# Routed experts: gate/up in 15 column chunks of up to 128, down products in one burst per tile

**Trace summary.** How to read it: one execution, slowest core, us unless ns; L and a number is a source line. 1 busy time by engine, 2 the same in 40 slices (tenths; PEclk the granted TensorE clock), 3 DMA queues, 4 the chain that set the end, 5 groups by cost and what they waited for, 6 DMA issues and landing times.

```text
span 1666.3 us, 44818 instructions
## 1 busy us (share of the span) xinstructions
PE 1546.8 (93%) x13246; PEld 1356.6 (81%) x13247; DVE 1048.8 (63%) x3396; ACT 923.1 (55%) x2053; POOL 612.2 (37%) x1077
## 2 busy tenths in 40 slices
PE   4898999999999999999999869999999999999998
PEld 3676767777777777777777769999999999999998
DVE  4877888888888888888888733343333433334333
ACT  3777777778777777777777722222222222222222
POOL 1333344444444444433333313333233332332333
PEclk9999999999999999999999989999999999999999
DMA  2234311111111111111000066877778777777785
GB/s 71 67 114 128 94 52 61 61 61 63 61 53 59 61 61 61 40 27 28 27 25 27 20 220 171 245 227 231 236 224 249 224 234 237 225 232 229 217 257 140
DMA packets 144597, 213.34 MB, mean 128 GB/s; under 512 B 15170, under 2 KB 101564, under 8 KB 144572
## 3 DMA queue, kind: packets, MB, share of 16 engines
q1 hardware_dynamic: 120028, 195.19, 35.4%
q0 software_dynamic: 24544, 17.84, 6.6%
HBM read 172.83 MB, written 40.15 MB: 128 GB/s over the span
## 4 chain that ended last, share of the span: by engine, by line
PE 65%; ACT 20%; issue 8%; DMA 4%; DVE 2%; POOL 0%; SPq 0%; POOLq 0%; DVEq 0%; ACTq 0%
PE bank L944 58%; ACT probsT L509 5%; ACT L556 4%; ACT L572 4%; DMA routed_rows<-row,rows 3%; ACT probs L504 3%; PE bank L972 2%; PE bank L987 2%; PE bank L1033 1%; PE bank L992 1%; ACT exp_logits L538 1%; PE bank L1139 1%; ACT hiddenT L497 1%; ACT xT L518 1%; ACT table_cue L572 1%
## 5 line engine op out<-in xcount | busy, mean ns | idle before, releaser
L898 DVE TENSOR_TENSOR hidden_unit<-bank,silu_unit 118x512 f32<-118x512 f32 x284 | 196.3, 691 | 418.2 <-ACT silu_unit L608 417.3
L944 PE MATMUL bank<-x_high,w_units 128*118 128x256 f32 x2272 | 440.1, 291 | 1.7 <-DMA w_units<-split_units 1.7
L608 ACT ACTIVATE silu_unit<-bank 118x512 f32<-118x512 f32 x284 | 169.5, 597 | 441.5 <-PE bank L944 441.5
L476 POOL DMA_INDIRECT out_rows<-weighted,rows_in x142 | 221.5, 1560 | 467.8 <-DMA out_rows<-weighted,rows_in 244.9
L944 PEld LDWEIGHTS bank<-x_high,w_units 128*118 128x118 f32 x2272 | 338.7, 181 | 2.1 <-DMA w_units<-split_units 2.1
L944 PE MATMUL bank<-x_low,w_units 128*118 128x256 f32 x1136 | 320.0, 282 | 0.0
L944 PE MATMUL bank<-down_experts,hidden_unit 118*128 x2272 | 299.4, 275 | 0.0
L944 PEld LDWEIGHTS bank<-down_experts,hidden_unit 118*128 118x128 f32 x2272 | 278.1, 191 | 0.0
L944 PE MATMUL bank<-up_shared,xnT 128*128 128x236 f32 x1024 | 251.4, 368 | 4.5 <-DVE hidden L768 4.3
L944 PEld LDWEIGHTS bank<-x_low,w_units 128*118 128x118 f32 x1136 | 204.4, 180 | 0.0
L944 PEld LDWEIGHTS bank<-up_shared,xnT 128*128 128x128 f32 x1024 | 178.0, 194 | 10.3 <-DVE hidden L768 5.3
(11 more groups left out here) (119 smaller groups left out, 2219.9 us busy)
## 6 DMA issues: line engine op xcount, KB each, us to landing
w_units<-split_units SPq DMA_DIRECT2D x284, 472.0 KB, 4.9
split_units<-split_out SPq DMA_DIRECT2D x32, 472.0 KB, 2.7
rows_in<-routed_rows SPq DMA_DIRECT2D x71, 130.0 KB, 2.2
raw_up<-in_up_units SPq DMA_DIRECT2D x8, 944.0 KB
x_in<-in_x SPq DMA_DIRECT2D x64, 64.0 KB
x_again<-in_x SPq DMA_DIRECT2D x64, 64.0 KB
out_rows<-out_tile SPq DMA_DIRECT2D x64, 64.0 KB
ctx_in<-in_ctx SPq DMA_DIRECT2D x64, 60.0 KB
```

The source lines that it names most:

```text
L476: pool.indirect_dma_start(out[:, :], bass.IndirectOffsetOnAxis(rows_in[slot][:, half, AT_TOKEN:].bitcast(I32), 0), weighted[n][half][:], N ...
L608: act.activation(silu_unit[u % 2][:], unit_banks[u % 2][0][0:CHUNK, :], ACT.Silu).then_inc(s["unit_silu"], 1)
L898: dve.tensor_tensor(hidden_unit[u][:], unit_banks[u % 2][1][0:CHUNK, :], silu_unit[u % 2][:], ALU.mult)\
L944: return pe.matmul(o_, l_, r_, start=start, stop=stop)
```

**Starting point.**

| what | value |
|---|---|
| time, median of 3 | 1672.63 us (1667.87 to 1674.18) |
| profiled execution | 1668.17 us, span 1666.3 us |
| PE busy | 1546.8 us (93%) |
| DVE, ACT, POOL busy | 1048.8 (63%), 923.1 (55%), 612.2 us (37%) |
| PE busy, 1100 to 1600 us | 100.00 us of each 100 us, 867 or 868 instructions |
| w_units loads (routed weights) | x284, 472.0 KB each, 4.9 us to landing |
| split into high (ACT) and low (POOL) | x32, 588 and 1207 ns at the median |

**Computes.**

```python
x = x + attention(layernorm(x), ctx_1024, ...)
h = layernorm(x)                                  # [64, 128, 128]

def _swiglu(x, gate_up, down):                    # gate_up [1876, 128], down [128, 938]
    h = jnp.einsum('bsd,fd->bsf', x, gate_up)
    g, u = jnp.split(h, 2, axis=-1)
    return jnp.einsum('bsi,di->bsd', jax.nn.silu(g) * u, down)

out = _swiglu(h, shared_gate_up, shared_down)
probs = softmax(h @ gate_weight.T)                # 8 experts
top_p, sel = top_k(probs, 2)
cw = weights of the two picked experts, scaled to a sum of 1, zero elsewhere
for e in range(8):
    out = out + cw[..., e:e + 1] * _swiglu(h, experts_gate_up[e], experts_down[e])
return x + out
```

**Patch.** The inner width is cut into seven chunks of 128 columns and one of 42. Units 0 to 2 hold two chunks of gate and of up; unit 3 holds one chunk of gate, one of up, and a mixed chunk of 106 columns with the last 42 columns of up at 0 and those of gate at 64. A tile so has 15 gate/up chunks of three matmuls instead of 16. All 16 down matmuls (32 passes) of a tile run in one burst in the next tile, behind its units 0 and 1. The banks of PSUM are dealt out anew (unit 0 has its own pair, units 1 and 2 share one, unit 3 has its own), and hidden_unit is doubled by tile, silu_unit is one for each unit. Weights in DRAM and in the loads are wider: 1024 columns for units 0 to 2, 874 for unit 3, where it was 944 for each.

```diff
--- before.py
+++ after.py
@@ -60,7 +60,12 @@
 SHAPE_CONSTS = [P, IN_GROUP, P, EXPERTS, EXPERTS, TILES_B, TAIL * ROW, 1]
 SMALL_WEIGHTS = [D, D, D, D, EXPERTS, 1, 1]
 UNITS = 4
-UNIT = 2 * CHUNK
+UNIT = 2 * P
+WHOLE = 2 * UNITS - 1
+LEFT = INNER - WHOLE * P
+GATE_AT = 64
+MIXED = GATE_AT + LEFT
+LOADED = (4 * UNIT, 4 * UNIT, 4 * UNIT, 2 * UNIT + 2 * P + MIXED)
 SPLITS = EXPERTS * UNITS
 SPLIT_AT = 12
 ORDER = (2, 3, 0, 1)
@@ -112,16 +117,15 @@
         with ExitStack() as attending:
             raw_up = attending.enter_context(nc.sbuf_tensor("raw_up", [D, SPLITS * 2 * UNIT], F32))
         w_units = [sb(f"w_units{n}", [D, UNITS * 4 * UNIT], F32R) for n in range(2)]
-        hidden_unit = [sb(f"hidden_unit{u}", [CHUNK, 2 * TILE]) for u in range(UNITS)]
+        hidden_unit = [[sb(f"hidden_unit{n}_{u}", [P, 2 * TILE]) for u in range(UNITS)] for n in range(2)]
         x_high = [sb(f"x_high{n}", [D, TILE], F32R) for n in range(2)]
         x_low = [sb(f"x_low{n}", [D, TILE], F32R) for n in range(2)]
-        silu_unit = [sb(f"silu_unit{n}", [CHUNK, 2 * TILE]) for n in range(2)]
+        silu_unit = [sb(f"silu_unit{u}", [P, 2 * TILE]) for u in range(UNITS)]
         rows_in = [sb(f"rows_in{slot}", [P, 2, ROW]) for slot in range(SLOTS)]
         weighted = [[sb(f"weighted{n}_{half}", [P, D]) for half in range(2)] for n in range(2)]
-        sb("rest_of_raw", [P, SPLITS * 2 * UNIT - 2 * UNITS * 4 * UNIT - UNITS * 2 * TILE - 4 * TILE - 4 * TILE - SLOTS * 2 * ROW - 4 * D])
         split_out = sb("split_out", [D, 4 * UNIT], F32R)
         probs, probsT = sb("probs", [P, HEADS, KEYS]), sb("probsT", [KEYS, HEADS, P])
-        down_experts = sb("down_experts", [CHUNK, EXPERTS * DOWN])
+        down_experts = sb("down_experts", [P, EXPERTS * DOWN])
 
 
         x_in, ctx_in = sb("x_in", [P, D]), sb("ctx_in", [KEYS, D])
@@ -191,8 +195,8 @@
         b_y = bank[7]
         b_router = bank[5]
         hidT_a = (bank[6], bank[4], bank[6], bank[5])
-        unit_banks = ((bank[0], bank[1]), (bank[2], bank[3]))
-        y_banks = (bank[4], bank[5])
+        unit_banks = ((bank[2], bank[3]), (bank[4], bank[5]), (bank[4], bank[5]), (bank[0], bank[1]))
+        UNIT_FREED = (1 - UNITS, 3 - UNITS, 2, 0)
         b_rows = bank[6]
 
         s = {name: sem(name) for name in (
@@ -245,7 +249,7 @@
             load_x_again(0, True)
             load_x(1)
             load_ctx(1)
-            sp.wait_ge(s["padded"], 2)
+            sp.wait_ge(s["padded"], 1)
             for n in range(2):
                 sp.dma_start(up_shared[:, n * PADDED:n * PADDED + INNER], t["up_shared"][:, n * INNER:(n + 1) * INNER])\
                   .then_inc(s["shared_loaded"], 16)
@@ -261,11 +265,11 @@
                 sp.dma_start(raw_up[:, bass.ds(e * UNITS * 2 * UNIT, UNITS * 2 * UNIT)].rearrange("p (u c) -> p u c", c=2 * UNIT),
                              t["up_units"][bass.ds(e, 1), :, :, :].rearrange("e u p c -> p (e u) c"))\
                   .then_inc(s["experts_loaded"], 16)
-                sp.dma_start(down_experts[:, bass.ds(e * DOWN, (CHUNKS - 1) * D)].rearrange("k (c d) -> k c d", d=D),
-                             t["down_experts"][bass.ds(e, 1), 0:whole, :].rearrange("e (c k) d -> k (e c) d", k=CHUNK))\
+                sp.dma_start(down_experts[:, bass.ds(e * DOWN, WHOLE * D)].rearrange("k (c d) -> k c d", d=D),
+                             t["down_experts"][bass.ds(e, 1), 0:WHOLE * P, :].rearrange("e (c k) d -> k (e c) d", k=P))\
                   .then_inc(s["experts_loaded"], 16)
-                sp.dma_start(down_experts[0:LAST, bass.ds(e * DOWN + (CHUNKS - 1) * D, D)],
-                             t["down_experts"][bass.ds(e, 1), whole:, :].rearrange("e k d -> (e k) d"))\
+                sp.dma_start(down_experts[0:LEFT, bass.ds(e * DOWN + WHOLE * D, D)],
+                             t["down_experts"][bass.ds(e, 1), WHOLE * P:, :].rearrange("e k d -> (e k) d"))\
                   .then_inc(s["experts_loaded"], 16)
 
             def store_split(i):
@@ -341,8 +345,8 @@
                 for u in units:
                     if not first:
                         sp.wait_ge(s["unit_done"], UNITS * (tile - 2) + (u + 1))
-                    sp.dma_start(w_units[n][:, u * 4 * UNIT:(u + 1) * 4 * UNIT].bitcast(F32),
-                                 split_units[bass.ds(expert * (UNITS * P) + u * P, P), :]).then_inc(s[f"unit_loaded{n}_{u}"], 16)
+                    sp.dma_start(w_units[n][:, u * 4 * UNIT:u * 4 * UNIT + LOADED[u]].bitcast(F32),
+                                 split_units[bass.ds(expert * (UNITS * P) + u * P, P), 0:LOADED[u]]).then_inc(s[f"unit_loaded{n}_{u}"], 16)
 
             def tile_loads(k, j, units_left=True, rows_left=True):
 
@@ -605,7 +609,12 @@
 
             def unit_silu(tile, u):
                 act.wait_ge(s["unit_done"], UNITS * tile + (u + 1))
-                act.activation(silu_unit[u % 2][:], unit_banks[u % 2][0][0:CHUNK, :], ACT.Silu).then_inc(s["unit_silu"], 1)
+                gates = unit_banks[u][0]
+                if u < UNITS - 1:
+                    act.activation(silu_unit[u][:], gates[:], ACT.Silu).then_inc(s["unit_silu"], 1)
+                else:
+                    act.activation(silu_unit[u][:, 0:TILE], gates[:, 0:TILE], ACT.Silu)
+                    act.activation(silu_unit[u][0:LEFT, TILE:], gates[GATE_AT:MIXED, TILE:], ACT.Silu).then_inc(s["unit_silu"], 1)
 
             def rowsT_high(tile, n):
                 act.wait_ge(s["rowsT_done"], tile + 1)
@@ -836,7 +845,6 @@
             for n in range(2):
                 dve.memset(up_shared[:, n * PADDED + INNER:(n + 1) * PADDED], 0.0)
             dve.memset(down_shared[:, (CHUNKS - 1) * D:], 0.0).then_inc(s["padded"], 1)
-            dve.memset(down_experts[:].rearrange("p (e c) -> p e c", c=DOWN)[:, :, (CHUNKS - 1) * D:], 0.0).then_inc(s["padded"], 1)
             dve.wait_ge(s["consts_loaded"], 16 * N_CONSTS)
             dve.tensor_copy(before[:], before32).then_inc(s["bf16_ready"], 1)
             dve.tensor_copy(next_row[:], first_row).then_inc(s["bf16_ready"], 1)
@@ -893,10 +901,15 @@
 
             shared_out(BATCHES - 1)
 
-            def unit_product(tile, u):
+            def unit_product(tile, n, u):
                 dve.wait_ge(s["unit_silu"], UNITS * tile + (u + 1))
-                dve.tensor_tensor(hidden_unit[u][:], unit_banks[u % 2][1][0:CHUNK, :], silu_unit[u % 2][:], ALU.mult)\
-                   .then_inc(s["unit_product"], 1)
+                gates, ups = unit_banks[u]
+                if u < UNITS - 1:
+                    dve.tensor_tensor(hidden_unit[n][u][:], ups[:], silu_unit[u][:], ALU.mult).then_inc(s["unit_product"], 1)
+                else:
+                    dve.tensor_tensor(hidden_unit[n][u][:, 0:TILE], ups[:, 0:TILE], silu_unit[u][:, 0:TILE], ALU.mult)
+                    dve.tensor_tensor(hidden_unit[n][u][0:LEFT, TILE:], gates[0:LEFT, TILE:], silu_unit[u][0:LEFT, TILE:],
+                                      ALU.mult).then_inc(s["unit_product"], 1)
 
             def rowsT_low(tile, n):
                 dve.wait_ge(s["x_high_ready"], tile + 1)
@@ -907,7 +920,7 @@
                 if not early:
                     dve.wait_ge(s["added"], 32 * (tile - 1))
                 for half in range(2):
-                    dve.tensor_scalar(weighted[n][half][:], y_banks[half][:, 0:D],
+                    dve.tensor_scalar(weighted[n][half][:], b_y[:, half * D:(half + 1) * D],
                                       rows_in[slot][:, half, AT_WEIGHT:AT_WEIGHT + 1], None, ALU.mult)\
                        .then_inc(s["y_tile_read"], 1)
 
@@ -915,14 +928,14 @@
 
                 tile, n = k * SLOTS + (j + AHEAD), (j + AHEAD) % 2
                 static = isinstance(tile, int)
-                unit_product(tile, 0)
-                unit_product(tile, 1)
+                unit_product(tile, n, 0)
+                unit_product(tile, n, 1)
                 if not (static and tile == 0):
                     weighted_of(tile - 1, 1 - n, (j + AHEAD - 1) % SLOTS, static and tile <= 2)
                 if not last:
                     rowsT_low(tile + 1, 1 - n)
-                unit_product(tile, 2)
-                unit_product(tile, 3)
+                unit_product(tile, n, 2)
+                unit_product(tile, n, 3)
 
             rowsT_low(0, 0)
             for j in range(1, SLOTS):
@@ -1144,32 +1157,34 @@
                 pe.wait_ge(s[f"unit_loaded{n}_{u}"], 16 * loads)
                 if u == 0:
                     pe.wait_ge(s["x_low_ready"], tile + 1)
-                if not (isinstance(tile, int) and tile == 0 and u < 2):
-                    pe.wait_ge(s["unit_product"], UNITS * tile + (u - 1))
-                for half in range(2):
-                    for c in range(2):
-                        to = unit_banks[u % 2][half][0:CHUNK, c * TILE:(c + 1) * TILE]
-                        at = u * 4 * UNIT + half * UNIT + c * CHUNK
-                        high = w_units[n][:, at:at + CHUNK]
```

(62 more changed lines are left out.)

**Forecast.** TensorE was taken to bound the routed stage's 71 tiles, with the chain of adds then holding the tile at about 9.23 us: 1672.6 - 16.3 + 2 = 1658 us, range 1646 to 1675.

**Effect.** Slower: a run takes 1.9% more time than it did.

The changed kernel takes 1702.79 us (median, 1700.03 to 1705.65) against 1670.41 us for the kernel before in the same runs: ratio 1.0194, 95% interval 1.0178 to 1.021, so about 32 us slower. The profiled execution has a span of 1703.8 us.

What follows compares the result with a forecast made beforehand.

Steps and rivals of the forecast that it cites:

- Three gate/up matmuls of 48 fewer: Routed stage, each of 71 tiles: three gate/up matmuls at 0.1175 us go, 0.35 us a tile, 25 us in all.
- the step that wider chunks cost nothing: Gate/up matmuls: chunks of 128 columns should not cost more, since the down weights already have 128 columns.
- The down passes stay at 32 and keep their price of 0.90 us for eight: Down product of each tile: 32 passes remain; a burst of eight takes 0.90 us whatever stands around it.
- What is saved lies on TensorE's path, which sets the end: Routed stage, from about 980 us: TensorE never idles, so all 25 us lie on the path setting the end.
- The longer chains of Silu and product are done before the burst wants them: Unit 3's product has some 2.8 us of the next tile's units 0 and 1 before the burst wants it.
- The chain of adds holds the tile at about 9.23 us: Adding rows to the output holds the tile at 9.23 us mean, PE alone asking 9.11; 16.3 us gained in 71 tiles.
- the weight loads' growth of 4.5%: Weight loads behind the adds' landings, 5.97 us a tile, grow from 3776 to 3946 columns, up to 0.27 us.
- The wide split and the longer last burst: Wider splits in the first stage and a longer last burst at the end cost together about 2 us.
- The prediction's strongest way to a slower kernel: Adds and loads land 0.27 us later on a 9.4 us chain: tile 9.65 us, 13 us more, 1688 us; slower: 0.07.

**Why the prediction was wrong.**

The forecast was 1658 us, faster; the kernel took 1702.79 us, 32 us slower than before.

The main cause is the chunk of 42 rows in the down product. Cutting 938 into seven chunks of 128 leaves a contraction over 42 rows, and where TensorE goes from passes over 128 rows to such a short pass, or back, the next weight load begins 0.31 us after the one before instead of 0.11 us. There are four such switches a tile (into and out of the chunk, in each half of 256 rows), 0.73 us a tile or 51 us in 70 tiles. With the same chunk padded with zeros to 128 rows, and the work of a tile otherwise the same, the burst of 32 passes fell from 4.32 to 3.73 us and the tile where TensorE sets it from 9.89 to 9.16 us. With 64 rows the burst still took 4.31 us, with 65 rows 3.74 us. With the short passes of both halves put side by side, two switches instead of four, the tile fell by 0.34 us, about half. The Trainium skill says, on the page "TensorEngine Tiling (Array Packing)", section "Tiling Modes", that "Mode switching requires drain", and lists a mode with row tiles of 64. The bound between 64 and 65 rows agrees with it; that the short passes run in such a mode is inferred, no run here shows it.

- **Three gate/up matmuls of 48 fewer, 0.35 us a tile, 25 us.** Nearly right: 0.28 us of gate/up work was gained in the changed kernel, and with the short chunk padded to 128 rows the whole tile fell from 9.47 to 9.16 us, by 0.31 us. Chunks of 128 columns stand 0.120 us apart, not 0.1175, against the step that wider chunks cost nothing.
- **The down passes stay at 32 and keep their price of 0.90 us for eight.** This is the step that failed; its 51 us outweigh all that the change saved. The price had been read from passes that all had 118 rows, and it was carried over to a chunk of 42, where the 32 passes took 4.36 us instead of 3.60 us. The count was right and the burst as such costs nothing: passes over 128 rows in it stand 0.11 us apart.
- **What is saved lies on TensorE's path, which sets the end.** Right, and it is why the 0.73 us were paid in full: in the changed kernel a tile is 9.89 us of TensorE's work without a wait, long enough for the adds and loads to hide behind it.
- **The longer chains of Silu and product are done before the burst wants them.** Right: in the changed kernel the down passes wait for a product only once, for 1.7 us ahead of the last burst, where no next tile's units stand in between.
- **The chain of adds holds the tile at about 9.23 us.** The mechanism is there, its size was too small, and it was not what decided: in the changed kernel it is hidden. The two intervals read from the kernel before, 9.22 and 8.76 us, give no such mean, so 9.23 us was a guess, as was the 9.4 us from which a slower kernel had been worked out. With the short chunk padded to 128 rows the chain holds the tile at 9.64 us at the mean, though TensorE alone would take 9.16, and that kernel took 1683.68 us, still 0.5% over the kernel before. So the forecast would have missed even without the switches. The mis-sized term is the weight loads' growth of 4.5%: put down at up to 0.27 us (from the whole hardware queue, which carries the rows too), it is worth at least 9.64 - 9.27 = 0.37 us, since in the padded kernel, with the loads cut back to the bytes of before, the tile was 9.27 us and the time 1656.13 us, 0.8% under the kernel before. With loads of half the bytes the time was 1648.69 us.
- **The wide split and the longer last burst, 2 us.** Too small, but it decides nothing. In the profiled executions the first tile's gate/up work began 5 us later (988.1 against 983.0 us) and the stretch behind the last tile's start grew by 4.6 us (24.0 against 19.3 us), the 1.7 us of waiting among them. The experiments' kernels, with much the same first stage, began the first tile at 983.3 to 989.6 us, so the later start cannot be put down to the change.

The prediction's strongest way to a slower kernel was that adds and loads land later, for a tile of 9.65 us and a time of 1688 us. The result came by another way, the switches; with the short chunk padded to 128 rows the priced way shows, at 9.64 us and 1683.68 us. That its price came so near is in part luck, as its 9.4 us did not come from the rows.

**What to carry to other kernels.**

When an inner width is cut into chunks of 128, look at what is left over as a contraction, not only as a column count: with 42 and with 64 rows it cost two switches each time it stood between full passes, about 0.18 us each (0.73 us for four), and padded with zeros to 65 or 128 rows it cost no switch. If padding is not possible, put all short passes side by side. And when the engine that sets the pace is to become faster by a few per cent, find out first how fast the next loop (here loads and adds that wait for each other's landing) can turn: it turned in 9.27 us or less with the bytes of before, and in 9.64 us with the wider loads of the same change, which so took back what TensorE had gained.

**What the runs showed of the hardware.**

The step between 64 and 65 rows of contraction is sharp: with the last down chunk of a tile padded to 64 rows its 32 down passes took 4.31 us, with 65 rows 3.74 us, each in one execution. A weight load of 42 rows takes 0.18 us in the trace, one of 128 rows 0.19 us, so the short load itself is no slower; what is lost is the 0.20 us by which the load at a switch begins later. The landing time of the weight loads moved more than in proportion to their size: 484.0 KB in 5.1 us, 512.0 KB in 5.7 us at the median, with the DMA engines' share at 0.79 and 0.77 of the time from 1100 to 1200 us. These loads differ in the length of a row, too, and the runs do not separate the two.
